# Row maximum of a hidden layer: two reductions over stored chunks in place of a running maximum

**Profiler page.** How to read it: one execution, slowest core, us unless ns; L and a number is a source line. 1 busy time by engine, 2 the same in 40 slices (tenths; PEclk the granted TensorE clock), 3 DMA queues, 4 the chain that set the end, 5 groups by cost and what they waited for, 6 DMA issues and landing times.

```text
span 444.8 us, 7318 instructions
## 1 busy us (share of the span) xinstructions
PE 329.9 (74%) x2466; PEld 241.3 (54%) x2466; DVE 307.0 (69%) x638; ACT 219.2 (49%) x402; POOL 105.9 (24%) x155
## 2 busy tenths in 40 slices
PE   2580288739889797798897977988979879856146
PEld 2460166427767565477675654776756557632034
DVE  3100447617598998775989987759899877679965
ACT  2510012514585685345856853458568534356722
POOL 9200032000123423201234232012442320112402
PEclk9996599979999989899999898999998989975557
DMA  9800902569000025590000254900003540000001
GB/s 176 108 24 22 336 1 41 95 79 114 1 1 1 1 38 95 86 159 0 0 0 0 40 95 85 159 0 0 0 0 44 91 83 1 2 0 1 0 0 55
DMA packets 105060, 22.65 MB, mean 51 GB/s; under 512 B 96618, under 2 KB 104275, under 8 KB 105043
## 3 DMA queue, kind: packets, MB, share of 16 engines
q1 hardware_dynamic: 101905, 21.93, 28.9%
q10 hardware_dynamic: 3138, 0.50, 0.8%
HBM read 14.54 MB, written 5.46 MB: 45 GB/s over the span
## 4 chain that ended last, share of the span: by engine, by line
PE 38%; DVE 15%; SPq 15%; DMA 13%; issue 8%; ACT 6%; POOL 3%; DVEq 0%; POOLq 0%; ACTq 0%
PE ps L609 9%; DMA tscr<-xn 6%; PE ps L705 6%; PE ps L734 6%; PE ps L648 6%; SPq L383 5%; SPq L382 5%; PE ps L758 4%; DMA vscr<-v 3%; SPq L336 3%; DVE acc L998 3%; DVE hs L992 3%; PE ps L676 3%; DVE amax L1011 2%; ACT patT L506 2%
## 5 line engine op out<-in xcount | busy, mean ns | idle before, releaser
L648 PE MATMUL ps<-wpT,patT 128*128 128x256 f32 (+1 forms) x240 | 59.8, 403 | 24.4 <-DVE h L870 21.2
L648 PEld LDWEIGHTS ps<-wpT,patT 128*128 128x128 f32 (+1 forms) x240 | 45.6, 196 | 33.8 <-DVE h L870 21.6
L534 ACT ACTIVATE region<-ps 111x606 f32<-111x606 f32 x32 | 21.6, 676 | 61.4 <-PE ps L609 61.4
L705 PE MATMUL ps<-kb,qT 128*64 128x296 f32 (+1 forms) x256 | 43.1, 457 | 3.0 <-ACT qT L523 2.0
L609 PE MATMUL ps<-cst,region 101*111 101x101 f32 (+1 forms) x256 | 39.8, 280 | 4.8 <-ACT region L528 4.8
L447 POOL TENSOR_SCALAR small<-mv 128x1 f32<-128x1 f32 x20 | 4.7, 233 | 155.2 <-DVE mv L936 155.2
L609 PEld LDWEIGHTS ps<-cst,region 101*111 101x111 f32 (+1 forms) x256 | 30.0, 176 | 19.8 <-issue 9.0
L676 PE MATMUL ps<-xlnT,wqkv 128*128 128x296 f32 x128 | 39.7, 441 | 0.7 <-ACT xlnT L515 0.7
L734 PE MATMUL ps<-vblk,region 111*37 111x51 f32 (+3 forms) x768 | 28.8, 219 | 13.2 <-DMA vblk<-vscr 10.8
L904 DVE TENSOR_REDUCE mxb<-ps 101x16 f32<-101x592 f32 x32 | 24.7, 770 | 19.3 <-PE ps L705 19.3
L515 ACT ACTIVATE xlnT<-ps 128x256 f32<-128x256 f32 (+1 forms) x20 | 7.3, 367 | 58.8 <-PE ps L609 58.8
(11 more groups left out here) (100 smaller groups left out, 682.1 us busy)
## 6 DMA issues: line engine op xcount, KB each, us to landing
xr<-in_x_dram SPq DMA_DIRECT2D x24, 288.0 KB, 5.8
kb<-kT SPq DMA_DIRECT2D x32, 74.0 KB, 4.0
region<-in_L_ffn_w_dram SPq DMA_DIRECT2D x2, 1024.0 KB, 7.4
vscr<-v SPq DMA_DIRECT2D x4, 512.0 KB, 3.6
vblk<-vscr SPq DMA_DIRECT2D x64, 32.0 KB
out_dram<-h SPq DMA_DIRECT2D x16, 128.0 KB, 1.7
vblk<-vscr SPq DMA_DIRECT2D x64, 5.0 KB
q<-in_L_tok_W_proj_dram SPq DMA_DIRECT2D x1, 768.0 KB, 5.5
```

The source lines that it names most:

```text
L648: ins = pe.matmul(bank(6 + t % 2)[0:r, 0:E], patT[:, c, t * P:t * P + r], wpT[:, c, :], start=(c == 0), stop=(c == PC - 1))
L705: ins = pe.matmul(bank(score_bank(p) + m)[64 * i:64 * i + w, 0:HALF], qT[:, m, img * TOKENS:img * TOKENS + w], kb[:, m, img].rearrange("p ...
```

**Starting point.**

| | before |
|---|---|
| median of 3 runs | 445.31 us |
| profiled execution | 446.71 us, span 444.8 us |
| VectorE (DVE) busy | 307.0 us, 69% |
| TensorE (PE) busy | 329.9 us, 74% |
| ScalarE (ACT) busy | 219.2 us, 49% |
| GpSimd (POOL) busy | 105.9 us, 24% |
| mean granted TensorE clock | 0.896 |
| ACT line 579, absolute values | 32, about 0.70 us each |
| DVE line 1011, running maximum | 28, median 767 ns |

**Reference program.**

```
def act_quant(x):
    scale = 127.0 / jnp.clip(jnp.max(jnp.abs(x), axis=-1, keepdims=True), 1e-05)
    return jnp.clip(jnp.round(x * scale), -128, 127) / scale

def bit_linear(x, w):                 # w is quantised to -1, 0, 1 times a mean
    return einsum('bsd,hd->bsh', act_quant(x), weight_quant(w))

h = bit_linear(x, w1)                 # 256 -> 1024
h = depthwise_conv1d(h, conv_w, conv_b)   # three taps along the tokens
h = silu(h)
return bit_linear(h, w2)              # needs max(abs(h)) of each token over all 1024 channels
```

**Patch.** The absolute value per chunk and the running maximum are gone. VectorE instead issues two `tensor_reduce` operations with absolute value over `u`: one over chunks 0 to 5 (3,552 elements a partition), at the place of absmax 5, and one over chunks 6 and 7 (1,184 elements), at the place of absmax 7. The view puts the chunk innermost, so that consecutive elements of a read lie 592 elements apart. `amax` has two halves, both are transposed (ten transposes in place of five), and the reductions of `scale2` read twice as many elements. The `acc` ring has three slots, and the first tap waits for silu and no longer for the maximum.

```diff
-RING, HS_RING = 4, 3
+RING, HS_RING = 3, 3
+MAX_PARTS = ((0, 6), (6, HC))
...
-        amax = sb("amax", [P, GT])
+        amax = sb("amax", [P, 2, GT])
...
             def hidden(g, c):
                 act.wait_ge(S["hs"], upto("hs", g, c + 1))
-                if c > RING:
-                    act.wait_ge(S["amax"], upto("amax", g, c - RING))
+                if c >= RING:
+                    act.wait_ge(S["u"], upto("u", g, c - RING + 1))
...
                 act.activation(u[:, c], acc[:, c % RING], ACT.Silu).then_inc(S["u"], 1)
-
-                act.wait_ge(S["u"], upto("u", g, c + 1))
-                act.activation(acc[:, c % RING] if c else amax[:, :], u[:, c], ACT.Abs).then_inc(S["mag"], 1)
...
                 for t in range(TILES):
-                    ins = transpose(bank(0, 2)[0:ROWS[t], t * P:(t + 1) * P], amax[:, t * P:t * P + ROWS[t]])
+                    for part in range(2):
+                        ins = transpose(bank(0, 3)[0:ROWS[t], (2 * t + part) * P:(2 * t + part + 1) * P],
+                                        amax[:, part, t * P:t * P + ROWS[t]])
...
             def absmax(g, c):
-                if c == 0:
-                    return
-                dve.wait_ge(S["mag"], upto("mag", g, c + 1))
-                if c >= 2:
-                    dve.wait_ge(S["amax"], upto("amax", g, c - 1))
-                dve.tensor_tensor(amax[:, :], acc[:, c % RING], amax[:, :], ALU.max).then_inc(S["amax"], 1)
+                for part, (lo, hi) in enumerate(MAX_PARTS):
+                    if c == hi - 1:
+                        dve.wait_ge(S["u"], upto("u", g, hi))
+                        if part == 0:
+                            dve.wait_ge(S["amt_filled"], upto("amt_filled", g, 0))
+                            dve.sem_inc(held, 1)
+                        dve.tensor_reduce(amax[:, part], u[:, lo:hi].rearrange("p c n -> p n c"), AX.X, ALU.max,
+                                          apply_absolute_value=True).then_inc(S["amax"], 1)
...
-                dve.tensor_reduce(small3[:, 0, 0:last], bank(0).rearrange("p (t q) -> p t q", t=last), AX.X,
+                dve.tensor_reduce(small3[:, 0, 0:last], bank(0, 2).rearrange("p (t q) -> p t q", t=last), AX.X,
                                   ALU.max).then_inc(S["am3"], 1)
-                dve.tensor_reduce(small3[0:ROWS[last], 0, last:TILES], bank(1)[0:ROWS[last], 0:P], AX.X,
+                dve.tensor_reduce(small3[0:ROWS[last], 0, last:TILES], bank(2)[0:ROWS[last], 0:2 * P], AX.X,
                                   ALU.max).then_inc(S["am3"], 1)
```

More of the change, by code:

```diff
@@ L95 @@
     clip1=2, inv1=2, sc1=2, q1s=TILES, q1=TILES, q1t_filled=QTURNS, q1t_evac=QTURNS, dg1=TILES, rb_filled=TILES,
-    rbc=1, g_filled=HC, hs=HC, acc0=HC, acc1=HC, side=len(SIDE_POOL), acc2_pool=len(SIDE_POOL), acc2=HC - len(SIDE_POOL), u=HC, mag=HC, amax=HC - 1, amt_filled=1, am3=2, clip2=1, inv2=1,
+    rbc=1, g_filled=HC, hs=HC, acc0=HC, acc1=HC, side=len(SIDE_POOL), acc2_pool=len(SIDE_POOL), acc2=HC - len(SIDE_POOL), u=HC, amax=2, amt_filled=1, am3=2, clip2=1, inv2=1,
     sc2=1, dg2=TILES, sb_filled=TILES, us=HC, q2=HC - len(ROUND_ACT) - len(ROUND_POOL), up_act=len(ROUND_ACT), q2_act=len(ROUND_ACT),
```

**Effect.** Run time went up by 3.8%.

| | before | after |
|---|---|---|
| median | 444.62 us (4 runs, 442.74 to 446.93) | 461.73 us (4 runs, 460.94 to 462.55) |
| ratio of the times | | 1.0383, 95% interval 1.0328 to 1.0437 |
| span of the profiled execution | 444.8 us | 459.9 us |
| DVE busy | 307.0 us | 318.7 us |
| ACT busy | 219.2 us | 198.6 us |

The kernel is 3.8% slower, 17.1 us by the medians and 15.1 us between the two traces. ScalarE gave up 20.6 us of work and VectorE took on 11.7 us more.

The account below looks back on a forecast made before the run. The prediction took VectorE to set the pace around the change. It summed +6.7 us in the last group and about +5 in each of the other three to about +21, giving 465 us, range 447 to 471.

Parts of the forecast that it names:

- The main cause: Both new VectorE reductions: reads stepping a whole chunk, 592 elements, cost more than the contiguous rate of about 1.1 ns an element.
- The size of that term: Strided reads pay about 1 ns an element extra, as ScalarE's patT write does: about 7.5 and 2.6 us for the reductions.
- VectorE sets the pace, and four maxima come off ahead of the last convolution: Last group: VectorE runs almost without a gap up to the row maximum; four maxima, 2.8 us, go before the last convolution.
- The last group: Reductions for maxima net +4.8 us, ten transposes for five 1.3, larger reduction over the partitions +0.6: +6.7 us.
- The first three groups: Each: 10.1 us less 4.8, less the 0.51 us wait and small gaps, plus 0.9: about +5 us.
- The step that failed: Other three groups, behind the maximum: an extra of only 0.9 us.
- a copy of v would be pushed back: Other three groups: keep_vals behind the maximum (0.41 us) is pushed back, and with it the store of v.
- a little: Of the sum of about +21 us over all groups, a little may be absorbed.
- The doubled transposes and reductions: Last group: ten transposes for five add 1.3 us at the low clock; reducing 1,024 elements, not 512, adds 0.6 us.
- ScalarE's relief costs the path little more than the 0.51 us wait: All groups: ScalarE loses eight activations a group, which cost the path little more than the wait for the last absolute value.
- The other side: Strided reads at contiguous rate, stage level, earlier store of v gives back 1 us a group: 444 us; within 1% had 0.20.

**Why the prediction was right, and where its terms were off.**

**The main cause was foreseen and is shown.** The kernel took 461.73 us against 444.62 before (ratio 1.0383, interval 1.0328 to 1.0437). The prediction said 465, in a range of 447 to 471, because a reduction that reads across chunks, 592 elements apart, would run well under VectorE's contiguous rate. It did: 6.14 us for six chunks. With the same reductions at the same places reading consecutive elements it took 3.85 us, and the kernel took 447.73 us, so 14.0 of the 17.1 us went with that step alone. Of these, 9.2 us are the four reductions themselves; of the rest a part followed from them (in the third group TensorE stood idle for 3.05 us and not 5.34 behind the large one), and 1.4 us are a difference of the two traces ahead of the first group, where nothing was changed. The Trainium skill, "SBUF — State Buffer", section "Specifications (TRN2)", says that lines are 16 bytes and that each crossing to a new one costs something unless a line is hit twice. The reductions over four and six chunks agree with it (4.15 and 6.14 us, 1.75 and 1.73 ns an element). The one over two chunks, which also changes its line at every element, does not: 1.40 us for 1,184 elements against 1.38 us when read consecutively. There the measurement decides. Other steps than 592 elements were not tried.

**The size of that term was wrong.** The prediction took about 1 ns extra for each element from ScalarE's strided write of patT and put 7.5 us on the large reduction and 2.6 us on the small one, 10.1 together. Measured were 6.14 and 1.40, 7.45 behind one another. The extra is 0.65 ns an element (6.14 less 3.85 us over 3,552) and nothing measurable at two chunks. A ScalarE write gave the right sign and the wrong size for a VectorE read.

**VectorE sets the pace, and four maxima come off ahead of the last convolution:** right. That convolution ended 2.4 us earlier in the last group and 2.6 us in the third; 2.8 were forecast.

**The last group:** +6.7 us forecast, +3.95 measured between the traces. The reductions account for the gap: they cost 4.9 us behind the last convolution (7.45 in place of 2.53) where the forecast had 7.6. The 1.3 us for ten transposes in place of five came as 1.07, the 0.6 for the larger reduction over the partitions as 0.67.

**The first three groups:** +5 each forecast, 3.2 to 3.7 measured, but by other terms, so that the near hit of the sum is in part luck. The step that failed is the one that let the transposes follow the maximum after a small extra there (0.9 us for them and the larger reduction over the partitions). In the third group that reduction (`scale2`) began 4.45 us after the maximum and not 0.86. A copy of v out of PSUM that frees a bank of the value product stood behind the large reduction, TensorE waited 5.34 us for it with the projection and the transposes behind, and then worked at 0.52 of its clock. With that one copy issued ahead of the reduction, 2.5 us lay between the maximum and `scale2`, and the kernel took 456.72 us, 5.0 less. The prediction did say that a copy of v would be pushed back, but it meant the last one and the store of v behind it, and that cost nothing: the store came 2.6 us later in the third group and its user, the second product of the attention, 5.3 us later. Indeed a part of the loss was given back there, which the forecast did not have in it beyond "a little". The kernel before had waited 1.1 to 1.3 us for the transfer of v in each of these groups, and after that wait TensorE's clock fell (granted 0.59 from 363.19 to 367.35), which cost 1.6 us more in the third group; after the change there was neither wait nor fall, 2.7 us in all. The oversized reductions and this gain on one side, the missed wait on the other, nearly cancelled.

**The doubled transposes and reductions:** in size about right in the last group. With only one half of the maximum transposed the kernel took 456.39 us, 5.3 less. In its trace the first two groups lost what they had gained to a patch product of 4.54 us in place of 2.86, at a lower clock.

**ScalarE's relief costs the path little more than the 0.51 us wait:** right. The kernel before without its 32 absolute values took 444.23 us, ratio 0.9981 (0.9936 to 1.0026), although ScalarE has 20.4 us less to do there (198.8 against 219.2 us busy).

**The other side,** level at about 444 us if the strided read ran at the contiguous rate, came close: with consecutive reads the ratio is 1.0067 (1.0041 to 1.0092), about 3 us above the kernel before, for the wait of TensorE and the doubled transposes remain. With consecutive reads, the copy ahead and one half transposed together it is 0.9871 (439.75 us), so nothing else in the change costs time on balance.

**What to carry to other kernels.**

Where an engine sets the pace, price a replacement by its elements, its access pattern and its place in the order. Two reductions of 4,736 elements together are no cheaper than seven maxima of 592 (5.2 us consecutive, against 4.8), and the view that makes them possible added 60% to the large one; measure the very shape, since two chunks an output were free here and four were not. And before a long instruction goes in front of small steps of the same engine, look at which engine waits for them: a 0.4 us copy behind a 6 us reduction stopped TensorE for 5 us, and the 6 us of work that followed ran at half the clock.

**What the runs showed of the hardware that was not expected.**

- `tensor_reduce` on VectorE, f32, inner step 592 elements: 1,184 elements with two an output 1.40 us, 2,368 with four 4.15 us, 3,552 with six 6.14 us; consecutive 1.38 us for 1,184 and 3.85 us for 3,552. What happens at three, or with another step, was not looked into.
- ScalarE writing `u` for 0.7 us beside a reduction did not slow it: two chunks 1.40 us with the write (last group) and without, four chunks 4.15 us with it (first three groups) and without.
- A fall of the granted clock moves with small changes of the schedule: after the same wait of 0.8 us, the same twelve patch products took 2.86 us in one kernel (granted 1.00) and 4.54 in two others (0.62). A gain of 1.7 us ahead of it can vanish so. Why it falls at one place and not at the other stays open.
